# A Gelu mixture layer whose routed tiles move between its two shared experts, with half of the gathers back beside the second one

**Profiler page.** One profiled execution on the slowest core, in us unless ns is written; L12 is line 12 of the kernel. 1 busy time (PEld: TensorE's weight loads), 2 busy tenths in 40 slices (PEclk: granted clock), 3 DMA queues, 4 the chain that ended last, 5 costly groups with the idle time before them and its releaser, 6 DMA issues.

```text
span 945.2 us, 21806 instructions
## 1 busy us (share of the span) xinstructions
PE 789.3 (84%) x7434; PEld 739.1 (78%) x7434; DVE 611.0 (65%) x1256; ACT 559.2 (59%) x1339; POOL 295.7 (31%) x320
## 2 busy tenths in 40 slices
PE   4987999778930089546999999999999999999992
PEld 3865677777920078446999999999999999999992
DVE  3888987704006359655477777777777777777752
ACT  4862422454620179233677787777777777777650
POOL 1760012534348348301212222223232322222111
PEclk9995999898975569555999999999999999999997
DMA  9602967576779100117054554315453633420000
GB/s 342 266 3 81 381 251 292 215 262 235 217 266 397 40 2 3 49 48 310 10 203 154 177 167 150 111 39 183 119 200 111 211 111 111 161 61 9 9 7 6
DMA packets 51297, 141.07 MB, mean 149 GB/s; under 512 B 6202, under 2 KB 29124, under 8 KB 46116
## 3 DMA queue, kind: packets, MB, share of 16 engines
q1 hardware_dynamic: 40116, 114.00, 32.9%
q0 software_dynamic: 9136, 9.77, 5.5%
q10 hardware_dynamic: 1984, 16.52, 4.4%
HBM read 106.65 MB, written 33.62 MB: 148 GB/s over the span
## 4 chain that ended last, share of the span: by engine, by line
PE 51%; DVE 3%; ACT 1%; DMA 1%; issue 1%; POOL 0%; DVEq 0%; POOLq 0%; ACTq 0%
PE kan_ps_h L1543 32%; PE kan_ps_y L1557 16%; PE kan_ps_slots L1224 1%; PE kan_ps_slots L1232 1%; DMA kan_slot_x<-normed_dram,slots 1%; PE kan_ps_lists L1210 1%; PE kan_ps_x L1531 0%; PE kan_ps_h L1206 0%; DMA out<-kan_y_sb,kan_slots_y 0%; ACT kan_xt L1590 0%; DVE kan_hf L1692 0%; DVE kan_hfar L1688 0%; DVE kan_hnear L1689 0%; ACT kan_hnear L1604 0%; DVE kan_hf L1696 0%
## 5 line engine op out<-in xcount | busy, mean ns | idle before, releaser
L1543 PE MATMUL kan_ps_h<-kan_xf,kan_w 128*128 128x128 f32 x2496 | 306.0, 276 | 0.0
L1543 PEld LDWEIGHTS kan_ps_h<-kan_xf,kan_w 128*128 128x128 f32 x2496 | 292.9, 193 | 0.0
L1557 PE MATMUL kan_ps_y<-kan_w,kan_hf 128*128 128x128 f32 x1248 | 154.1, 277 | 8.3 <-DVE kan_hf L1696 8.3
L1557 PEld LDWEIGHTS kan_ps_y<-kan_w,kan_hf 128*128 128x128 f32 x1248 | 147.3, 194 | 8.8 <-issue 8.8
L1773 POOL DMA_INDIRECT out<-kan_y_sb,kan_slots_y x39 | 63.3, 1624 | 237.8 <-ACT kan_y_sb L1641 237.8
L1688 DVE TENSOR_TENSOR kan_hfar<-kan_ht,kan_hfar 128x1024 f32<-128x1024 f32 x39 | 47.9, 1229 | 84.4 <-ACT kan_hnear L1604 84.4
L540 DVE TENSOR_TENSOR sw_raw<-sw_raw,sw_scal 128x4096 f32<-128x4096 f32 x8 | 35.4, 4425 | 89.2 <-DMA sw_scal<-in_scalers 89.2
L958 POOL DMA_INDIRECT f_slot_x<-normed_dram,f_tokens x39 | 49.4, 1265 | 135.9 <-DVE f_rows L1074 67.7
L1590 ACT ACTIVATE kan_ht<-kan_hu,kan_biases 128x256 f32<-128x256 f32 x156 | 66.2, 496 | 13.6 <-DVE kan_hu L1715 13.6
L256 PE MATMUL a_ps_Z<-consts,a_xn 128*128 128x128 f32 x32 | 10.7, 334 | 74.5 <-ACT a_xn L329 74.5
L928 ACT ACTIVATE f_slot_h<-f_ps_up,f_wr 128x128 f32<-128x128 f32 x156 | 44.7, 371 | 36.2 <-DMA f_wr<-in_experts 20.6
(11 more groups left out here) (243 smaller groups left out, 1626.8 us busy)
## 6 DMA issues: line engine op xcount, KB each, us to landing
kan_w<-w_dram SPq DMA_DIRECT2D x16, 2048.0 KB, 7.7
kan_w<-w_dram SPq DMA_DIRECT2D x16, 1024.0 KB, 5.2
sw_raw<-in_experts SPq DMA_DIRECT2D x6, 2048.0 KB, 10.2
w_dram<-sw_raw SPq DMA_DIRECT2D x5, 2048.0 KB, 11.9
sw_raw<-in_experts SPq DMA_DIRECT2D x6, 1024.0 KB, 11.9
w_dram<-sw_raw ACTq DMA_DIRECT2D x3, 2048.0 KB, 8.0
f_wr<-in_experts SPq DMA_DIRECT2D x20, 258.0 KB, 4.7
w_dram<-sw_raw SPq DMA_DIRECT2D x5, 1024.0 KB, 14.7
```

The costliest lines, as they stand in the source:

```text
L1543: mm = eng.matmul(ps_h[n % 2][:, m, :], w12[n % 2][:, at:at + P], rhs, start=(c == 0), stop=(c == BASES))
L1557: mm = eng.matmul(ps_y[n % 2][:, :], lhs, w3[n % 2][:, i * P:(i + 1) * P], start=(i == 0), stop=(i == CH1 * FEAT - 1))
```

**Old kernel.**

| | us |
|---|---|
| median of 3 runs (lowest, highest) | 947.11 (940.69, 947.17) |
| the profiled execution | 947.09 |
| its span in the trace | 945.2 |
| attention 0, to about | 76 |
| Gelu layer, to about | 322 |
| attention 1, to about | 396 |
| spline layer, to the end | 945 |

**Task.**

```python
x = x + _L0_conv_ref(_ln_c(x), ...)      # attention 0
t = t + _L0_ffn_ref(_ln_t(t), ...)       # Gelu layer: the one that is changed
x = x + _L1_conv_ref(_ln_c(x), ...)      # attention 1
t = t + _L1_ffn_ref(_ln_t(t), ...)       # spline layer

def _L0_ffn_ref(x, gate_w, gate_b, sw1, sb1, sw2, sb2, rw1, rb1, rw2, rb2):
    t = x.reshape(-1, d)
    hs = gelu(einsum('td,nfd->ntf', t, sw1) + sb1[:, None, :])        # 2 shared experts, 512 wide
    shared = einsum('ntf,ndf->td', hs, sw2) + sb2.sum(axis=0)
    probs = softmax(t @ gate_w.T + gate_b, axis=-1)                   # 8 routed experts, the best 2 count
    top_v, top_i = jax.lax.top_k(probs, K)
    cw = zeros_like(probs).at[arange(T)[:, None], top_i].add(top_v)
    hr = gelu(einsum('td,efd->etf', t, rw1) + rb1[:, None, :])
    oe = einsum('etf,edf->etd', hr, rw2) + rb2[:, None, :]
    return shared + einsum('etd,te->td', oe, cw)
```

**Modification.**

- The first shared expert comes first, then the lists, then the 39 routed tiles, and then the second shared expert (steps 4 to 7). The fourth downward product stands behind `list_slots`; `count` stands ahead of the first one.
- Sixteen of the 32 gathers back go out during the second shared expert: two for each step at its second and fourth upward product, two at the middle (`halfway`) and the end of its downward product. The other sixteen follow without a wait. VectorE adds in groups of 8, 8, 8, 4, 2 and 2.
- A spline expert is loaded in four transfers (two of 1024, then 1024 and 384 KB) and stored in three (of 1024 KB each). Stores 1, 2 and 3 and loads 4, 5 and 6 are placed piece by piece on ScalarE's queue behind routed tiles 6 to 38; store 4, load 7 and stores 5 to 7 are on SyncE's behind the routed tiles.
- VectorE prepares experts 1 to 7 in pieces: eight operations of 128x512 where there was one of 128x4096, four for each of the next two, and two at the end. It prepares none between the gate and the tokens; experts 1 to 6 come behind them and the first shared expert, ahead of the adds of the second, and expert 7 in the middle of these.
- In attention, `shift` is made ahead of the wait for the weights, ScalarE normalises the first tile without them, and in attention 1 the weights are fetched ahead of the clearing of semaphores.

The diff, without the lines that only rename or declare:

```diff
                 stats_scalar(eng)
-                arrived(eng)
                 eng.preload_act_table(ACT.Exp)
-                eng.wait_ge(ready, 2)
+                eng.wait_ge(ready, 1)
...
                 for i in range(TILES + LAST):
+                    if i == 1:
+                        arrived(eng)
+                        eng.wait_ge(ready, 2)
...
                 stats_vector(eng)
+                eng.scalar_tensor_tensor(shift[:, :], moments[:, :, 0], -1.0, rstd[:, :], ALU.mult, ALU.mult)\
+                   .then_inc(ready, 1)
                 arrived(eng)
...
-                eng.scalar_tensor_tensor(shift[:, :], moments[:, :, 0], -1.0, rstd[:, :], ALU.mult, ALU.mult)\
-                   .then_inc(ready, 1)
...
+        if e >= self.BUFFERS and i == 0:
+            eng.wait_ge(self.stored[a], 16 * self.STORE_PIECES * (e // self.BUFFERS))
+        if i < 2:
+            half = slice(i * self.FIRST // 2, (i + 1) * self.FIRST // 2)
+            eng.dma_start(raw[:, half], weights[e, :, half]).then_inc(self.loaded[a], 16)
+        elif i == 2:
+            eng.dma_start(raw[:, self.FIRST:].rearrange("p (k c) -> p k c", k=CH1),
+                          weights[e, :, W12:].rearrange("p (k c) -> p k c", k=CH1)[:, :, 0:BASES * P])\
+               .then_inc(self.loaded[a], 16)
+        else:
+            eng.dma_start(self.scal[a][:, :], self.d["scalers1"][e, :, :]).then_inc(self.loaded[a], 16)
...
+    def prepare_in_pieces(self, eng, e):
+
...
+        eng.wait_ge(self.loaded[a], 16 * self.LOAD_PIECES * (e // self.BUFFERS + 1))
+        for c in range(BASES):
+            ins = eng.tensor_tensor(first[:, c, :], first[:, c, :], scal12, ALU.mult)
+        ins.then_inc(self.scaled[a], 1)
+        for k in range(CH1):
+            for c in (slice(0, FOLDS), slice(FOLDS, BASES)):
+                ins = eng.tensor_tensor(last[:, k, c, :], last[:, k, c, :],
+                                        scal3[:, k, :].unsqueeze(1).to_broadcast([P, FOLDS, P]), ALU.mult)
+        ins.then_inc(self.scaled[a], 1)
+        eng.wait_ge(self.scaled[a], 2 * (e // self.BUFFERS) + 1)
+        for c in range(FOLDS):
+            ins = eng.tensor_tensor(first[:, c, :], first[:, c, :], first[:, FOLDS + c, :], ALU.subtract)
+        ins.then_inc(self.folded[a], 1)
+        eng.wait_ge(self.scaled[a], 2 * (e // self.BUFFERS) + 2)
+        for k in range(CH1):
+            eng.tensor_tensor(last[:, k, 0:FOLDS, :], last[:, k, 0:FOLDS, :], last[:, k, FOLDS:, :],
+                              ALU.subtract).then_inc(self.folded[a], 1)
...
+        if i < 2:
+            half = slice(i * self.FIRST // 2, (i + 1) * self.FIRST // 2)
+            eng.dma_start(self.w12_dram[rows, half], self.raw[a][:, half]).then_inc(self.stored[a], 16)
+        else:
+            eng.dma_start(self.w3_dram[rows, :], self.raw[a][:, self.FIRST:]).then_inc(self.stored[a], 16)
...
-        BACK = 8
+        BACKS = [0, 8, 16, 24, 28, 30, PAIRED]
...
-        STORE = {1: 3, 7: 4}
-        LOAD = {14: 6}
+        STORE = {6: (1, 0), 8: (1, 1), 10: (1, 2), 12: (2, 0), 14: (2, 1), 16: (2, 2),
+                 27: (3, 0), 29: (3, 1), 31: (3, 2)}
+        LOAD = {15: (4, 0), 17: (4, 1), 18: (4, 2), 19: (4, 3), 21: (5, 0), 23: (5, 1), 25: (5, 2), 26: (5, 3),
+                35: (6, 0), 36: (6, 1), 37: (6, 2), 38: (6, 3)}
...
 
                 splines.store(eng, 0)
                 splines.load(eng, 3)
-                splines.store(eng, 1)
-                splines.load(eng, 4)
                 eng.wait_ge(lots_ok, 1)
...
                     store(n - 1)
+                splines.store(eng, 4)
                 splines.load(eng, 7)
...
+                            if t == GROUP // 2 - 1:
+                                mm.then_inc(halfway, 1)
...
-                for s in range(STEPS + 1):
-                    if s < STEPS:
-                        go_up(s)
-                    if TURNS <= s < STEPS:
-                        turn_mix(s - TURNS)
+                for s in range(TURNS):
+                    go_up(s)
+                    if s == 1:
+                        count()
                     if s >= 1:
                         go_down(s - 1)
-                    if s == 1:
-                        count()
-                    if s == LISTED:
-                        list_slots()
+                list_slots()
+                go_down(TURNS - 1)
...
+                eng.wait_ge(acted, TURNS * CH0)
                 for n in range(2):
                     turn_x(n)
-                eng.wait_ge(added, STEPS)
                 for n in range(SLOT_TILES + 1):
                     slot_up(n)
                     turn_x(n + 2)
+                    if n == 1:
+                        eng.wait_ge(added, TURNS)
                     slot_down(n - 1)
+
+                eng.wait_ge(h_ok, SLOT_TILES)
+                for s in range(TURNS, STEPS + 1):
+                    if s < STEPS:
+                        go_up(s)
+                        turn_mix(s - TURNS)
+                    if s == TURNS:
+                        eng.wait_ge(y_ok, SLOT_TILES)
+                    else:
+                        go_down(s - 1)
...
-                for s in range(STEPS):
+                for s in range(TURNS):
                     gelus(s)
-                    if s == TURNS:
-                        eng.wait_ge(kept, 32)
-                    if s >= TURNS:
-                        copy_mix(s - TURNS)
-                    if s == STEPS - 2:
-                        splines.store(eng, 2)
-                splines.load(eng, 5)
...
-                        splines.store(eng, STORE[n])
+                        splines.store_piece(eng, *STORE[n])
                     if n in LOAD:
-                        splines.load(eng, LOAD[n])
+                        splines.load_piece(eng, *LOAD[n])
+
+                eng.wait_ge(kept, 32)
+                for s in range(TURNS, STEPS):
+                    gelus(s)
+                    copy_mix(s - TURNS)
...
-                for m in range(PAIRED):
-                    gather_back(m)
+
+                m = 0
+                for s in range(TURNS, STEPS + 1):
+                    if s < STEPS:
+                        for c in (1, 3):
+                            eng.wait_ge(up, s * CH0 + c)
+                            eng.sem_inc(gate_sem, 1)
+                            gather_back(m, m // 8)
+                            m += 1
+                    if s > TURNS:
+                        eng.wait_ge(halfway, s - TURNS)
+                        eng.sem_inc(gate_sem, 1)
+                        gather_back(m, m // 8)
+                        eng.wait_ge(down, s)
+                        eng.sem_inc(gate_sem, 1)
+                        gather_back(m + 1, (m + 1) // 8)
+                        m += 2
+                for j in range(2, len(BACKS) - 1):
+                    for m in range(BACKS[j], BACKS[j + 1]):
+                        gather_back(m, j)
...
-                splines.begin(eng, 1)
...
-                eng.wait_ge(chosen_ok, 1)
-                eng.tensor_tensor(mix[:, :, SHARED:], chosen[:, :, :], probs[:, :, :], ALU.mult).then_inc(mixed, 1)
-                splines.finish(eng, 1)
-                add_shared(0)
                 eng.wait_ge(counted, 1)
...
-                add_shared(1)
+                add_shared(0)
...
-                add_shared(2)
-                splines.prepare(eng, 2)
                 eng.wait_ge(listed, 1)
...
-                add_shared(3)
-                add_shared(4)
-                splines.begin(eng, 3)
-                add_shared(5)
-                splines.finish(eng, 3)
+                for s in range(1, TURNS):
+                    add_shared(s)
+                eng.wait_ge(chosen_ok, 1)
+                eng.tensor_tensor(mix[:, :, SHARED:], chosen[:, :, :], probs[:, :, :], ALU.mult).then_inc(mixed, 1)
+
+                for e in range(1, 4):
+                    splines.prepare_in_pieces(eng, e)
...
+                for e in range(4, 7):
+                    splines.prepare_in_pieces(eng, e)
+                add_shared(4)
+                add_shared(5)
+                splines.prepare_in_pieces(eng, 7)
                 add_shared(6)
-                splines.begin(eng, 4)
                 add_shared(7)
-                splines.finish(eng, 4)
-
-                for e in range(5, EXPERTS):
-                    splines.prepare(eng, e)
 
...
-                    eng.wait_ge(in_back[j], 16 * BACK)
-                    for m in range(j * BACK, (j + 1) * BACK):
+                    eng.wait_ge(in_back[j], 16 * (BACKS[j + 1] - BACKS[j]))
+                    for m in range(BACKS[j], BACKS[j + 1]):
...
-                for s in gelu_sems:
-                    eng.sem_clear(s)
                 eng.dma_start(w1_sb[:, :], d["w1"]).then_inc(s_w1, 16)
                 eng.dma_start(bp_row[:, :], d["rows1"][:, P:]).then_inc(s_w1, 16)
```

(2 more changed lines are left out.)

43 lines of the change are left out of this document (22 added, 21 removed).

**Forecast.** One engine issuing gathers (53.4 us) behind the routed tiles was taken as the bound; 130.5 + 98 + 40 + 24 + 4.15 = 296.65 against 330.15, 33.5 us earlier, gave 947.1 - 33.5 = 913.6 us, range 898 to 935.

**After the run.** Run time went down by 2.8%.

| | us |
|---|---|
| before, median of 4 runs (lowest, highest) | 944.58 (940.69, 947.17) |
| after, median of 4 runs (lowest, highest) | 918.29 (915.97, 920.34) |
| ratio, with its 95% interval | 0.9723 (0.9687 to 0.9758) |
| profiled execution after, and its span | 915.97, 914.2 |

The account below looks back on a forecast made before the run.

Parts of the forecast that it names:

- the sum of the path: Times up to attention 1's first tile: 296.65 us against 330.15, 33.5 us earlier; chance 0.55.
- To the first routed product: Gate, list, tokens and first gather, up to the first routed product: at 130.5 us, bounds 128 to 136.
- The routed tiles: First routed product to last copied result: 98 us, set by DMA engines (97.5) and not TensorE (82); bounds 89 to 106.
- Rival 2: Routed tiles: stalls go with bytes, 20.1 MB make 39.5 us of stall, 121.5 us for the tiles, 937 in all; chance 0.15.
- the gain of smaller pieces is eaten by twice the bytes: Routed tiles: splines move 20.1 MB against 9.8 before, so 98 us against 101.3 before.
- L: Time of the routed tiles, to the last copied result: 98 us forecast, 101.3 before; whole kernel 815.6 + L.
- The second shared expert: Its products behind the routed tiles: four steps of 9.88 us, 40 with the change-over; late adds by VectorE move nothing.
- The gathers left over: Behind the last shared product: number 15 and sixteen unpaced at 1.24 us each, then last adds; 24 us against 53.4.
- Nothing is behind them on GpSimd but more gathers, so these waits cost nothing: Sixteen gathers paced by the second shared expert's products during its 40 us: the waits cost nothing.
- Rival 4: Pacing does nothing: VectorE's pieces or late landing hold the sixteen gathers, some 20 us later, 933.6; chance 0.06.
- The block's end: Last add to attention 1's first normalised tile: 4.15 us instead of 8.4, a gain of 4.2, bounds 0 and 4.4.
- Attention 0: Attention edits in attention 0: the tables wait for nothing that late, so no gain.

Follow-up runs that it names:

- bare tiles: Changed kernel with no spline transfer in the routed tiles, stores and loads in a row behind them; the routed tiles took 82.2 us.
- thin loads: Changed kernel with loads of experts 4 to 6 cut to 16 columns a piece; 73 us of DMA work, routed tiles 92.3 us.

**Why the prediction was right, and where its steps were not.**

**The whole.** Sign, size and range held: 918.3 for 913.6. The mechanism that carried it, the 53.4 us between the last copied result and the last add covered in part by the second shared expert, is what the windows after show. That the sum of the path came within 1.1 us is luck, since its errors of 2 to 5 us go both ways.

**To the first routed product:** 125.8 for 130.5. The order of list, tokens and gather was right. The list ran where the step had it, right behind the third downward product (115.4 for 117.9); the whole block began 2.3 us earlier (73.6 for 75.9), which varies by 3 us from run to run. The other 2.2 us lie behind the first gather: both tiles were there within 4.6 us of its start (120.58 to 125.19), where the step put 5.2 to the landing and 1.24 for the second. Runs with this code turned the first tile at 124.7 to 128.8.

**The routed tiles.** The number was near, 101.5 for 98 (within the bounds of 89 and 106; the other runs with these tiles lie up to 111.2 in the step's reading). That the DMA engines and not TensorE set them holds for 72 us, from 141 to 213, and not for the rest. The step took L as the larger of two sums, engines or transfers, over all tiles. Both sums were well sized: 82.2 us for 82 by the engines, 0.90 x 101.4 = 91 us of DMA work for 97.5. But a run with 73 us of DMA work, less than the engines need, still took 92.3: the two limits alternate along the tiles, and the larger of the sums is too little. The number is near in part by luck, since 6 us less of DMA work and 10 us in which the DMA engines were not busy nearly cancel. No term had the lower granted clock behind a pause, 9.2 of the 20.1 us beyond the bare tiles. Rival 2, stalls that go with bytes, fits in form, at 1.0 to 1.1 us a megabyte in the three traces with pieces, where it took 2.0 from before; in whole transfers back to back it is 1.7. The prediction had "the gain of smaller pieces is eaten by twice the bytes". That holds: before and after, L is 101.

**The second shared expert:** 37.6 for 40; TensorE began it during the last result's wait. Its adds behind the preparations moved nothing, as the step had it.

**The gathers left over:** the step that failed. "Nothing is behind them on GpSimd but more gathers, so these waits cost nothing" is true in its first half, and the second does not follow: those gathers are the ones that set the end. Without the waits the row would have had 27 of 32 out by the last product instead of 14. The step compared the changed kernel with the one before and not with the same kernel without the pace, which costs 12 us. Rival 4 was right that a gather is held beside VectorE's pieces, but only for two of them (2.58 and 6.23 us).

**The block's end.** The 4.15 us from the last add to attention 1's first tile were found as 6.7. The edit's 4.2 us came; the term that was missing is GpSimd's leaving, by which attention 1 begins 3.5 us behind the last statistics. It lay in the trace of before, where GpSimd's last gather ends at 316.62 and its first work in attention 1 starts 6.42 us later, but the adds covered it up to a microsecond.

**Attention 0** at nothing was right.

**What to carry to other kernels.**

When a row of equal steps on one engine sets the end, count how many of them a pace lets out before the work that covers them is over; if the row alone is longer than its cover, start it at once. A large transfer beside small ones is paid by the small ones, whichever engine issues it: split it and spread the pieces, and price it stretch by stretch, by stall per megabyte where such transfers lie, not by the sum of DMA time over the whole. Before bytes are moved out of a full stretch, read the DMA share of the stretch that receives them.

**What had not been expected of the hardware.**

- GpSimd left a block 6.1 to 6.5 us behind the end of its last indirect transfer (6.12 in four runs, 6.42, 6.43 and 6.45 in three); in these the last gather landed 2.4 to 2.7 us after its start. Two runs show 8.5 and 9.7; in them the last gathers landed after 6.0 and 7.1 us and VectorE worked to some 2 us before the end. What makes the rest there is open.
- Gathers in an unbroken row pass VectorE's 0.69 us pieces with at most 0.3 us lost, and wait out its 4.4 us instruction (5.09 us). A gather that came after a wait was in three runs held over many pieces, up to 7.36 us.
- In the routed tiles 10 MB of spline transfers cost 10 us already at a mean DMA share of 0.79, in stretches where the share was 0.95 to 1.03; a megabyte cost 1.0 to 1.1 us in pieces of at most 1 MB (up to 1.6 in the slowest of seven runs) and 1.7 in transfers of up to 2 MB issued back to back.
- Nearly half of that price was TensorE's granted clock: 9.2 of 20.1 us in the changed kernel. In the thin loads it made 24 products in 4 us at a clock of 0.59 and 39 at 1.00.
